# Attention scores from two exact 12-bit parts in float32r, two heads on the two halves of TensorE's array, causal masks still added by whole-array products

## The chip, the cores and the metric

One core of one Trainium2 chip runs the whole kernel as one program. The metric is the time of one execution on the device in microseconds. The engines are PE (TensorE, matrix products into PSUM), DVE (VectorE), ACT (ScalarE), POOL (GpSimd) and SP (SyncE, which issues the DMAs); they run side by side and meet at semaphores.

## The reference

The input x is (4, 1024, 128), all in float32. Two layers follow each other, each with a residual and a layer norm: a state-space mixer, and an attention with a mixture of experts behind it.

```python
x = L0_attn_x
x = _layernorm(x + _L0_attn_ref(x, ...))          # state-space mixer (a causal convolution per channel)
x = _layernorm(x + _L0_ffn_ref(x, ...))
# inside _L0_ffn_ref: 16 heads of 8 columns, T = 1024, B = 4
h = conv3(layernorm(x)); q, k, v = split(h @ attn_w)
q = q * cos + _rotate_half(q) * sin               # k likewise
scores = einsum('bqhd,bkhd->bhqk', q, k) / sqrt(8)
scores = where(causal, scores, -1e30)
y = einsum('bhqk,bkhd->bqhd', softmax(scores), v).reshape(B, T, C)
x = x + y @ proj_w
x = x + _moe(x, ...)       # the expert of the largest router logit, out of 4, chosen per token
```

## The kernel before

The order on each engine is written out by hand; semaphores join the engines.

*First stage* (`pe.Fori(0, 2)`, two batches a turn): the mixer, the first norms, the convolution and the products for q, k and v. DVE's `turn` (L1272 to L1276) rotates q and k into `tq`. To keep float32 exactness in bf16 products, each of q and k is then cut into three bf16 parts: ACT casts (L1010, L1012), POOL subtracts (L1546, L1550), and SP stores each part to DRAM (`q_parts`, `k_parts`, L498). ACT's copies of v into `v_all` (L1016) stand behind its casts. In the array's rows the parts are multiplied out, all nine pairs: q's 24 rows (three parts by eight columns) are staged three times over, each part of k three times, 72 rows, and from row 96 three rows of q carry minus the maximum, against ones in k.

*Staging.* `stage(b, g)` on SP (L507 to L514) loads the four heads of group g of batch b: one DMA for `qs` (a leading dimension of three copies, 576 KB), three for `ks` (three copies of 8 rows, 192 KB each), one that clears the rows of the maxima (24 KB). `max_rows` (L520) later writes those rows. The order on SP is: staging of groups 0 and 1, the loads of the experts' weights (`w_exp`, eight DMAs, 3 MB), staging of groups 2 and 3, then `max_rows` of group 0. DVE and POOL clear the tiles first (L1297, L1298, L1558).

*Attention.* For each of 16 groups (4 heads of 4 batches) there are two passes. Pass one finds each query's largest score, pass two has the scores again, turned, less that maximum, takes the exponential and weighs the values:

- `max_unit` (PE): one product per head into one of two banks (`ps`, L718), up to 512 keys for 128 queries. Where the unit holds the diagonal block, a product of the identity with `mask_q` adds -1e30 (L724). DVE reduces the unit (`reduce_unit`, L1306), and PE may refill the bank then. 38 units a group.
- After the last unit DVE combines (`combine`, L1311), PE turns the maxima (`turn_max`, L611 from `mx`), ACT negates (L1025), POOL cuts into three parts (`max_parts`, L1575 to L1581), SP writes the rows.
- `exp_unit` (PE): two or four heads a unit, one product a head into a pair of banks (L738), the diagonal with `mask_k` (L744); ACT takes the exponential (L1064). 20 units a group.
- `weigh` (PE): the values' products in float32 (L761), four heads at once on the four 32-column strips of the array, two f32 records per head; twelve groups of eight records a group of heads.

The two passes are interleaved. PE's `step(n)` has twenty iterations k: iterations 0 to 6 do the last seven exp units of group n-2, iterations 7 to 19 the first thirteen of group n-1, and beside each one or two max units of group n. One iteration is, in order:

```python
exp_unit(...)                       # then, in each iteration
max_unit(n, mb, g, done_m)
# turn_max at k == 1, turn_out at k == 5 and 12
weigh(...)                          # of the exp unit two iterations back; nothing after the first of two
if maxima and done_m < (k + 1) * NMU // NEU:
    max_unit(n, mb, g, done_m)      # the second max unit
```

The exp units of iterations 1 to 12 hold diagonal blocks, those of 13 to 19 and of 0 don't. *Last*, the rest of the layer and the experts (`beside`, then a loop over 36 tiles of tokens) follow.

Of the kernel before, what the change touches and what calls it, by code (L numbers as in the profile page):

```python
# [31 lines left out]
NB = 4  # L32
# [19 lines left out]
ONE_PAIR = float(np.array([0x3F803F80], np.uint32).view(np.float32)[0])  # L52
# [7 lines left out]
C_COS, C_SIN = 3 * P, 3 * P + T  # L60
# [16 lines left out]
def constants():  # L77
# [8 lines left out]
    d = n // NH  # L86
# [66 lines left out]
def place(n, heads, i):  # L153

    at = heads.index(i)
    per = 4 if n == 128 else 2 if n == 256 else 1
    return at // per, (at % per) * n


def layer_kernel(nc, const, x, log_a, b_w, c_w, d_vec, ln1_w, ln1_b, ln2_w, ln2_b, conv_w,  # L160
                 attn_w, proj_w, router_w, expert_wv, expert_proj, out):
    ctx = ExitStack()
    with ctx:
# [27 lines left out]
        ones = sb("ones", [32, P])  # L191
        zero3 = sb("zero3", [3, T], BF16)
# [36 lines left out]
        part = [[ra(f"part{k}_{j}", [P, T], BF16) for j in range(3)] for k in range(2)]  # L229
# [23 lines left out]
        for g in range(HG):  # L253
            qs.append(rb(f"qs{g}", [P, 4, T], BF16))
            ks.append(rb(f"ks{g}", [P, 4, T], BF16))
# [3 lines left out]
        mx = [rb(f"mx{n}", [P, 4, KT]) for n in range(2)]  # L259
        mxb = [rb(f"mxb{n}", [P, 4, 4]) for n in range(2)]  # L260
        m_neg = rb("m_neg", [32, P])
        m_res = rb("m_res", [32, P])
        m_part = [rb(f"m_part{j}", [32, P], BF16) for j in range(3)]
# [55 lines left out]
        q_parts = nc.dram_tensor("q_parts", (NB, 3, HD, NH, T), BF16, kind="Internal").ap()  # L319
        k_parts = nc.dram_tensor("k_parts", (NB, 3, HD, NH, T), BF16, kind="Internal").ap()  # L320
# [39 lines left out]
        s_cast1 = [sem(f"part1_ready{k}") for k in range(2)]  # L360
        s_rest1 = [sem(f"rest1_ready{k}") for k in range(2)]
        s_cast2 = [sem(f"part2_ready{k}") for k in range(2)]
        s_cast3 = [sem(f"part3_ready{k}") for k in range(2)]
# [5 lines left out]
        s_qclear = sem("last_query_slots_cleared")  # L369
# [6 lines left out]
        s_mg = sem("group_maxima_ready")  # L376
        s_mt = sem("maxima_transposed")
        s_mn = sem("maxima_negated")
        s_mpc = sem("max_part_steps")
        s_mp = sem("max_parts_ready")  # L380
# [52 lines left out]
        VC_CREDIT = ROPE_CREDIT = CAST3_CREDIT = 1  # L433
# [4 lines left out]
        STAGE = 16 * 5  # L438
        MROW = 16 * 3
# [26 lines left out]
        def _(sp):  # L466
# [25 lines left out]
            with sp.Fori(0, 2) as i:  # L492
                for u in range(2):
                    for k, dram in ((0, q_parts), (1, k_parts)):
                        for j, s, credit in ((0, s_cast1, 0), (1, s_cast2, 0), (2, s_cast3, CAST3_CREDIT)):
                            sp.wait_ge(s[k], 2 * i + u + 1 + credit)
                            dst = dram[2 * i + u].rearrange("j d h t -> j (d h) t")[j]
                            sp.dma_start(dst, part[k][j][:, :]  # L498
                                         ).then_inc(s_stored[k], 16)


            for k in range(2):
                sp.wait_ge(s_stored[k], 16 * 3 * (NB - 1) + STORED_CREDIT)
            def stage(b, g):
                q_g = q_parts[b].rearrange("j d h t -> (j d) (h t)")[:, 4 * g * T:4 * (g + 1) * T]
                k_g = k_parts[b].rearrange("j d h t -> (j d) (h t)")[:, 4 * g * T:4 * (g + 1) * T]
# [7 lines left out]
                sp.dma_start(qs[g][96:99, :, :], zero3[:, :].unsqueeze(1).broadcast_to([3, 4, T])  # L514
                             ).then_inc(s_stage[g], 16)

            def max_rows(n, g):
                sp.wait_ge(s_mp, n + 1)
                for j in range(3):
                    sp.dma_start(qs[g][96 + j:97 + j, :, :], m_part[j][:, :]).then_inc(s_mrow, 16)  # L520

            for g in range(HG):
                sp.wait_ge(s_clear, g + 1)
                if g >= 2:
                    sp.wait_ge(s_qclear, g - 1)
                stage(0, g)
                if g == 1:
                    for u in range(2):
                        sp.wait_ge(s_stored[u], 16 * 3 * NB + STORED_CREDIT)
# [77 lines left out]
        def _(pe):  # L607
# [102 lines left out]
            def max_unit(n, b, g, idx):  # L710
                t, k0, nk, heads, chunk = MAXU[idx]
                bank = MBANK + idx % 2
# [4 lines left out]
                for a, h in enumerate(heads):  # L717
                    last = mm(ps[:, bank, a * nk:(a + 1) * nk], qs[g][:, h, t * P:(t + 1) * P],  # L718
                              ks[g][:, h, k0:k0 + nk], start=(a == 0),
                              stop=(not diag), skip_group_check=True)  # L720
                if diag:
                    m = len(heads)
                    o = ps[:, bank, 0:m * nk].rearrange("p (h k) -> p h k", h=m)[:, :, nk - P:nk]
# [4 lines left out]
            def exp_unit(n, g, idx):  # L728
                half, j, q0, nq, heads = EXPU[idx]
                pair = 2 * (idx % 2)  # L730
# [4 lines left out]
                for h in heads:  # L735
                    bank, col = place(nq, heads, h)
                    first = col == 0
                    last = mm(ps[:, pair + bank, col:col + nq], ks[g][:, h, j * P:(j + 1) * P],  # L738
# [924 lines left out]
```

## Time and profile before

| | |
|---|---|
| median of three runs | 1029.73 us (1028.78 to 1031.35) |
| the profiled execution | 1025.02 us, its span 1023.2 us |
| PE, DVE, ACT, POOL busy | 79%, 60%, 44%, 18% of the span |
| first stage | to about 180 us |
| attention, from the first max unit to the last | about 200 to 743 us |
| DMA over the span | 45.5 MB, 43 GB/s to and from HBM |

The profile shows one execution. Times in its views are in us from the start of the span, mean durations in ns. A busy PE includes the time for which a product's result is under way, so the distance between the starts of two products that follow each other tells more of the rate than the duration of either. PEld is the load of the stationary operand, which may overlap the product before it.

### The profile page before, as it was taken

To read this page: it belongs to the slowest core of one execution; us is meant where nothing else is said; L and a number is where in the kernel's file an instruction comes from. 1 tells how busy PE (TensorE), PEld (TensorE's weight loads), DVE (VectorE), ACT (ScalarE), POOL (GpSimd) and SP (SyncE) were. 2 spreads that over 40 slices of the span, in tenths; PEclk is the share of its full clock that TensorE was granted. 3 is DMA by queue.
4 is the path that set the end of the run, shared out by engine and by line. 5 is a ranking of instruction groups with operands and counts; after the bars stand their busy time and mean duration, and the time that the engine had idled before them with its cause. 6 is when DMAs were issued, how large, how long until landed. Compare 5 with 4: busy or idle time off the path is not lost.

```text
span 1023.2 us, 16912 instructions
## 1 busy us (share of the span) xinstructions
PE 813.1 (79%) x5289; PEld 418.0 (41%) x5290; DVE 610.9 (60%) x1281; ACT 447.4 (44%) x586; POOL 188.6 (18%) x198
## 2 busy tenths in 40 slices
PE   1765965182999999998999989999978851999950
PEld 1633832020344443443344334434445451566640
DVE  5576477382777777776777767777733253233317
ACT  2123223000665656655665556556555420455533
POOL 5016217200000000000000000000003316122232
PEclk9979888556999999999999999999988755899985
DMA  3012002341010001100110011000000001111123
GB/s 113 1 42 103 21 0 113 101 150 73 1 49 36 26 39 49 50 28 24 49 49 29 27 46 48 27 26 1 2 3 21 22 18 54 30 43 43 41 82 103
DMA packets 27286, 45.54 MB, mean 45 GB/s; under 512 B 6304, under 2 KB 18768, under 8 KB 24912
## 3 DMA queue, kind: packets, MB, share of 16 engines
q1 hardware_dynamic: 25040, 40.14, 11.2%
q0 software_dynamic: 2176, 4.48, 1.4%
q8 instruction: 43, 0.70, 0.3%
q14 instruction: 27, 0.22, 0.1%
HBM read 30.42 MB, written 13.39 MB: 43 GB/s over the span
## 4 chain that ended last, share of the span: by engine, by line
PE 64%; DVE 13%; issue 8%; DMA 5%; POOL 5%; ACT 3%; SPq 1%; DVEq 0%; ACTq 0%; POOLq 0%
PE ps L761 15%; PE ps L718 14%; PE ps L738 10%; PE ps L917 6%; PE ps L611 5%; PE ps L935 3%; DVE mx L1306 3%; PE ps L744 3%; PE ps L724 3%; DVE mxb L1306 2%; DMA qs<-m_part 2%; DMA qs<-zero 2%; POOL h_sorted L1607 1%; POOL tr L1546 1%; PE ps L808 1%
## 5 line engine op out<-in xcount | busy, mean ns | idle before, releaser
L1064 ACT ACTIVATE pT<-ps 128x1024 f32<-128x1024 f32 (+1 forms) x320 | 299.9, 939 | 258.7 <-PE ps L744 166.5
L1306 DVE TENSOR_REDUCE mx<-ps 128x1 f32<-128x512 f32 (+3 forms) x432 | 276.6, 668 | 124.1 <-PE ps L724 68.8
L718 PE MATMUL ps<-ks,qs 128*128 128x512 bf16 (+3 forms) x768 | 236.2, 344 | 40.0 <-DMA qs<-zero 27.3
L738 PE MATMUL ps<-qs,ks 128*128 128x512 bf16 (+3 forms) x768 | 181.8, 333 | 25.7 <-DMA qs<-m_part 18.7
L761 PE MATMUL ps<-pT,vs 128*32 128x512 f32 (+3 forms) x1536 | 169.3, 515 | 0.0
L718 PEld LDWEIGHTS ps<-ks,qs 128*128 128x128 bf16 x768 | 70.2, 99 | 205.8 <-DVE mx L1306 106.9
L1306 DVE TENSOR_REDUCE mxb<-ps 128x1 f32<-128x384 f32 (+3 forms) x176 | 107.4, 638 | 36.2 <-PE ps L724 33.5
L738 PEld LDWEIGHTS ps<-qs,ks 128*128 128x128 bf16 x768 | 64.5, 99 | 92.9 <-ACT pT L1064 26.8
L724 PE MATMUL ps<-mask_q,ident_b 128*128 128x128 bf16 (+2 forms) x352 | 89.8, 255 | 0.0
L1575 POOL TENSOR_TENSOR m_part<-m_neg,ones 32x128 bf16<-32x128 f32 x16 | 7.1, 444 | 416.4 <-ACT m_neg L1025 416.4
L917 PE MATMUL ps<-w_exp,hT_t 128*128 x144 | 71.8, 623 | 1.3 <-ACT hT_t L1100 1.3
L1461 DVE TENSOR_TENSOR act_v<-ps,gate 128x512 f32<-128x512 f32 x36 | 24.9, 692 | 72.4 <-PE ps L917 72.4
L744 PE MATMUL ps<-mask_k,ident_b 128*128 128x128 bf16 (+2 forms) x352 | 60.8, 248 | 0.0
L761 PEld LDWEIGHTS ps<-pT,vs 128*32 128x32 f32 x1536 | 30.8, 109 | 52.2 <-issue 45.1
L1619 POOL DMA_INDIRECT y_rows<-y_row,y_id x36 | 34.5, 958 | 90.5 <-DVE y_row L1474 72.7
L744 PEld LDWEIGHTS ps<-mask_k,ident_b 128*128 128x128 bf16 x352 | 35.4, 101 | 26.7 <-issue 4.2
L1607 POOL DMA_INDIRECT h_sorted<-zz,dest x32 | 30.9, 966 | 73.7 <-DVE dest L1415 65.2
L685 PE MATMUL ps<-hc,w_qk 128*128 128x512 f32 x32 | 22.8, 850 | 25.0 <-DVE hc L1260 17.0
L1107 ACT ACTIVATE gate<-ps 128x512 f32<-128x512 f32 x36 | 21.5, 597 | 43.1 <-PE ps L917 43.1
L935 PE MATMUL ps<-w_exp,act_T 128*128 x288 | 38.2, 276 | 0.7 <-DVE y_row L1474 0.6
L724 PEld LDWEIGHTS ps<-mask_q,ident_b 128*128 128x128 bf16 x352 | 35.5, 101 | 5.0
L935 PEld LDWEIGHTS ps<-w_exp,act_T 128*128 128x128 f32 x288 | 35.0, 192 | 1.2 <-issue 1.2
(197 smaller groups left out, 852.3 us busy)
## 6 DMA issues: line engine op xcount, KB each, us to landing
qs<-q_parts SPq DMA_DIRECT2D x16, 576.0 KB
ks<-k_parts SPq DMA_DIRECT2D x48, 192.0 KB
q_parts<-part SPq DMA_DIRECT2D x12, 256.0 KB, 2.0
k_parts<-part SPq DMA_DIRECT2D x12, 256.0 KB, 2.0
h_row<-h_sorted SPq DMA_DIRECT2D x36, 64.5 KB, 1.8
xt<-in_L_attn_x_dram SPq DMA_DIRECT2D x4, 512.0 KB, 4.6
w_exp<-in_L_ffn_expert_wv_dram SPq DMA_DIRECT2D x4, 512.0 KB, 8.5
yg<-y_rows SPq DMA_DIRECT2D x4, 512.0 KB, 4.0
```

Of the source, the lines that this page charges most:

```text
L611: return nc.tensor.transpose(out_, in_, ident[0:k, 0:k])
L718: last = mm(ps[:, bank, a * nk:(a + 1) * nk], qs[g][:, h, t * P:(t + 1) * P], ks[g][:, h, k0:k0 + nk], start=(a == 0), stop=(not diag), sk ...
L724: last = mm(o, ident_b[:, :], mask_q[:, :].unsqueeze(1).broadcast_to([P, m, P]), start=False, stop=True, skip_group_check=True)
L738: last = mm(ps[:, pair + bank, col:col + nq], ks[g][:, h, j * P:(j + 1) * P], qs[g][:, h, q0:q0 + nq], start=first, stop=(not diag), skip_ ...
L744: last = mm(o, ident_b[:, :], mask_k[:, :].unsqueeze(1).broadcast_to([P, per, P]), start=False, stop=True, skip_group_check=True)
L761: last = mm(ps[VW * h:VW * h + VW, OBANK, q0 - 512 * half:512], vs[par][:, j, h, :], pT[u % 4][:, a * nq:(a + 1) * nq], start=(j == 0), st ...
L917: mm(ps[:, 2 * s2 + v, :], hT_t[s2][:, :], w_exp[:, e, v * DFF:(v + 1) * DFF], start=True, stop=True).then_inc(s_gv, 1)
L935: last = mm(ps[:, YBANK, 0:D], act_T[s2][:, f, :], w_exp[:, e, at:at + D], start=(f == 0), stop=(f == FT - 1))
L1064: A(dst, src, ACT.Exp, scale=SCALE).then_inc(s_ex, 1)
L1306: V.tensor_reduce(dst, ps[:, 6 + idx % 2, 0:m * nk].rearrange("p (h k) -> p h k", h=m), AX_X, ALU.max).then_inc(s_mr, 1)
L1607: G_.indirect_dma_start(out=h_sorted, out_offset=bass.IndirectOffsetOnAxis(ap=dest[:, b, r:r + 1], axis=0), in_=zz[b % 2][:, r, :], in_off ...
L1619: G_.indirect_dma_start(out=y_rows, out_offset=bass.IndirectOffsetOnAxis(ap=y_id[s4][:, 0:1], axis=0), in_=y_row[s4][:, :], in_offset=None ...
```

## The change

q and k are cut into two parts of 12 significant bits each (an AND with 0xFFFFF000, and the rest), kept as 32-bit numbers, and multiplied as `float32r`. Four pairs of parts make 32 rows of the array, two more carry the parts of the maximum, so a head takes 34 rows, and even heads stand on rows 0 to 33, odd heads on rows 64 to 97. The banks follow the half. The identity and the masks stay bf16 and use all 128 rows.

```diff
+F32R = mybir.dt.float32r
+HIGH = 0xFFFFF000
...
-            k = 4 if n == 128 else 2 if n == 256 else 1
-            out += [(t, 512 * chunk, n, tuple(range(h, h + k)), chunk) for h in range(0, 4, k)]
+            heads = ((0, 2), (1, 3)) if n <= 256 else ((0,), (1,), (2,), (3,))
+            out += [(t, 512 * chunk, n, h, chunk) for h in heads]
...
+def place(n, heads, h):
+    return h % 2, (h - heads[0]) // 2 * n
+def rows(h, k):
+    return slice(64 * (h % 2), 64 * (h % 2) + k)
+KR = 4 * HD
+KM = KR + 2
...
-            qs.append(rb(f"qs{g}", [P, 4, T], BF16))
+            qs.append(rb(f"qs{g}", [P, 2, T], F32R))
...
-                sp.dma_start(qs[g][0:72, :, :].rearrange("p h t -> p (h t)"),
-                             q_g.unsqueeze(0).broadcast_to([3, 24, 4 * T])
-                             ).then_inc(s_stage[g], 16)
-                for i in range(3):
-                    sp.dma_start(ks[g][24 * i:24 * i + 24, :, :].rearrange("p h t -> p (h t)"),
-                                 k_g[8 * i:8 * i + 8].unsqueeze(0).broadcast_to([3, 8, 4 * T])
+                for r in range(2):
+                    sp.dma_start(qs[g][64 * r:64 * r + KR, :, :].rearrange("p s t -> p (s t)").bitcast(F32),
+                                 q_g[g, r].unsqueeze(0).broadcast_to([2, 2 * HD, 2 * T])
                                  ).then_inc(s_stage[g], 16)
+                    for j in range(2):
+                        at = 64 * r + 2 * HD * j
+                        sp.dma_start(ks[g][at:at + 2 * HD, :, :].rearrange("p s t -> p (s t)").bitcast(F32),
+                                     k_g[g, r, j].unsqueeze(0).broadcast_to([2, HD, 2 * T])
+                                     ).then_inc(s_stage[g], 16)
+                    sp.dma_start(qs[g][64 * r + KR:64 * r + KM, :, :].bitcast(F32),
+                                 zero2[:, :].unsqueeze(1).broadcast_to([2, 2, T])
...
-                sp.wait_ge(s_mp, n + 1)
-                for j in range(3):
-                    sp.dma_start(qs[g][96 + j:97 + j, :, :], m_part[j][:, :]).then_inc(s_mrow, 16)
+                sp.wait_ge(s_mn, n + 1)
+                for r in range(2):
+                    sp.dma_start(qs[g][64 * r + KR:64 * r + KM, :, :].bitcast(F32),
+                                 m_neg[32 * r:32 * r + 32, :]).then_inc(s_mrow, 16)
...
-                    last = mm(ps[:, bank, a * nk:(a + 1) * nk], qs[g][:, h, t * P:(t + 1) * P],
-                              ks[g][:, h, k0:k0 + nk], start=(a == 0),
+                    last = mm(ps[:, MBANK + r, a * nk:(a + 1) * nk], qs[g][rows(h, KM), h // 2, t * P:(t + 1) * P],
+                              ks[g][rows(h, KM), h // 2, k0:k0 + nk], start=(a == 0),
...
-                    last = mm(ps[:, pair + bank, col:col + nq], ks[g][:, h, j * P:(j + 1) * P],
-                              qs[g][:, h, q0:q0 + nq], start=first, stop=(not diag), skip_group_check=True)
+                    last = mm(ps[:, pair + bank, col:col + nq], ks[g][rows(h, KM), h // 2, j * P:(j + 1) * P],
+                              qs[g][rows(h, KM), h // 2, q0:q0 + nq], start=(col == 0), stop=(not diag),
...
-                        A(part[k][0][:, :], tq[k][:, :], ACT.Copy).then_inc(s_cast1[k], 1)
-                        act.wait_ge(s_rest1[k], m + 1)
-                        A(part[k][1][:, :], tr[k][:, :], ACT.Copy).then_inc(s_cast2[k], 1)
...
+                    dve.wait_ge(s_sum[k], 2 * i + u + 1)
+                    dve.wait_ge(s_stored[k], 32 * (2 * i + u) + STORED_CREDIT)
+                    V.tensor_scalar(part[k][0][:, :].bitcast(U32), tq[k][:, :].bitcast(U32), HIGH, None,
+                                    ALU.bitwise_and).then_inc(s_high[k], 1)
...
-                V.tensor_tensor(mx[par][:, :, 4:8], mx[par][:, :, 4:8], mxb[par][:, :, :], ALU.max
-                                ).then_inc(s_mg, 1)
+                chain.link(V.tensor_tensor(mx[par][:, :, :, 4:8], mx[par][:, :, :, 4:8], mxb[par][:, :, :, :], ALU.max))
+                high, low = mxs[par][:, :, 0, :, :], mxs[par][:, :, 1, :, :]
+                chain.link(V.tensor_scalar(high.bitcast(U32), mx[par][:, :, :, :].bitcast(U32), HIGH, None,
+                                           ALU.bitwise_and))
+                V.tensor_tensor(low, mx[par][:, :, :, :], high, ALU.subtract).then_inc(s_mg, 1)
...
-                        G_.tensor_tensor(tr[k][:, :], tq[k][:, :], part[k][0][:, :], ALU.subtract
-                                         ).then_inc(s_rest1[k], 1)
-                        pool.wait_ge(s_rest1[k], m + 1)
-                        pool.wait_ge(s_cast2[k], m + 1)
-                        G_.tensor_tensor(part[k][2][:, :], tr[k][:, :], part[k][1][:, :], ALU.subtract
-                                         ).then_inc(s_cast3[k], 1)
+                        pool.wait_ge(s_high[k], m + 1)
+                        G_.tensor_tensor(part[k][1][:, :], tq[k][:, :], part[k][0][:, :], ALU.subtract
+                                         ).then_inc(s_low[k], 1)
```

With it go the following. There are 40 max units instead of 38: units of up to 256 keys hold the two heads of one half. POOL's `max_parts` and its clearing of `qs` go, and DVE's of `qs` too; `ks` is set to 1.0. The maximum is cut by DVE's AND and subtraction in `combine`. The exponential always reads the pair of banks, half of the elements from each. The weights' columns for q and k are put into another order by eight small copies on POOL instead of three, and the DRAM layout of the parts follows it. `weigh` only reads from other places in `pT`.

## Rows read from the trace of the kernel before

**Rows 1.** DVE timeline: start and duration in us, engine, line, operation, tiles, count.

```profile
277.04 0.18 DVE L1311 TENSOR_TENSOR mx<-mx,mxb 128x16 f32<-128x16 f32 x1
...
407.34 0.17 DVE L1311 TENSOR_TENSOR mx<-mx,mxb 128x16 f32<-128x16 f32 x1
...
439.87 0.17 DVE L1311 TENSOR_TENSOR mx<-mx,mxb 128x16 f32<-128x16 f32 x1
...
742.90 0.17 DVE L1311 TENSOR_TENSOR mx<-mx,mxb 128x16 f32<-128x16 f32 x1
```

**Rows 2.** Two stretches: length, busy PE, PEld, DVE, ACT, POOL; PEclk, DMA share, GB/s.

```profile
408.31:421.55 13.24, 13.24 (x117) 6.43 (x114) 9.58 (x17) 7.38 (x9) 1.72 (x4) 1.00 0.05 14
421.55:440.84 19.29, 18.75 (x135) 7.22 (x133) 15.09 (x27) 12.41 (x15) 0.45 (x1) 1.00 0.13 56
```

**Rows 3.** PE timeline within one step.

```profile
433.17 1.06 PE L761 MATMUL ps<-pT,vs 128*32 128x512 f32 x8
434.16 0.39 PE L718 MATMUL ps<-ks,qs 128*128 128x512 bf16 x1
434.39 0.59 PE L738 MATMUL ps<-qs,ks 128*128 128x512 bf16 x2
434.82 0.91 PE L718 MATMUL ps<-ks,qs 128*128 128x512 bf16 x2
...
436.36 1.07 PE L761 MATMUL ps<-pT,vs 128*32 128x512 f32 x8
```

**Rows 4.** DVE timeline, same stretch; in brackets the idle time before, its releaser.

```profile
434.59 1.94 DVE L1306 TENSOR_REDUCE mx<-ps 128x1 f32<-128x512 f32 x3 [0.63 <-PE ps L718]
```

**Rows 5.** Chain of work that ended last: start, duration in us, what.

```profile
180.09 0.96 SPq L507
...
183.38 16.57 DMA qs<-zero
...
235.14 19.76 DMA qs<-m_part
```

**Rows 6.** Stretches on SP: length, PEclk, DMA share of sixteen engines, GB/s.

```profile
215.00:218.00 3.00, 0.50 0.97 294
...
239.00:254.00 15.00, 0.50 0.18 77
420.00:434.00 14.00, 1.00 0.20 83
```

**Rows 7.** Groups of DVE instructions by form: count, busy us, mean ns, idle before.

```profile
L1298 DVE MEMSET ks<- 128x2048 f32 x4 | 7.1, 1765 | 1.5 <-issue 1.5
...
L1258 DVE TENSOR_SCALAR hc<-hT,vecs 128x1024 f32<-128x1024 f32 x4 | 3.0, 749 | 4.6 <-ACT hT L1001 4.6
```

**Rows 8.** ACT timeline, end of the first pass of the first stage.

```profile
101.89 2.04 ACT L1016 ACTIVATE v_all<-ps 128x512 f32 x4
```

**Rows 9.** DVE timeline, end of the first stage.

```profile
170.81 1.23 DVE L1276 TENSOR_TENSOR tq<-tq,tr 128x1024 f32<-128x1024 f32 x1
```

**Rows 10.** POOL timeline, end of the first stage.

```profile
177.33 2.13 POOL L1550 TENSOR_TENSOR part<-tr,part 128x1024 bf16<-128x1024 f32 x1 [1.23 <-ACT part L1012]
```

**Rows 11.** Timeline of all engines, around the start of a value group.

```profile
407.00 0.38 PE L724 MATMUL ps<-mask_q,ident_b 128*128 128x512 bf16 x1
407.31 0.16 PEld L761 LDWEIGHTS ps<-pT,vs 128*32 128x32 f32 x8 [0.26 <-issue]
```

**Rows 12.** PE timeline, around the turning of the maxima.

```profile
409.08 0.27 PE L724 MATMUL ps<-mask_q,ident_b 128*128 128x256 bf16 x1
409.19 0.27 PE L611 MATMUL ps<-cst,mx 128*32 128x128 f32 x1
409.30 0.38 PE L718 MATMUL ps<-ks,qs 128*128 128x256 bf16 x2
```

**Rows 13.** Groups of PE's weight loads by form.

```profile
L718 PEld LDWEIGHTS ps<-ks,qs 128*128 128x128 bf16 x768 | 70.2, 99 | 205.8 <-DVE mx L1306 106.9 <-DVE mxb L1306 50.3 <-issue 39.9
...
L935 PEld LDWEIGHTS ps<-w_exp,act_T 128*128 128x128 f32 x288 | 35.0, 192 | 1.2 <-issue 1.2
```

**Rows 14.** Chain of work that ended last, at the end of attention.

```profile
751.94 1.87 PE ps L761 x8
```

More of the change, by code:

```diff
@@ L59 @@
 C_IDENT, C_MASKQ, C_MASKK = 0, P, 2 * P
[L60 removed]
+C_COS = 3 * P
+C_SIN = C_COS + T
 C_DS = C_SIN + T
@@ L228, in layer_kernel @@
         tr = [ra(f"tr{k}", [P, T]) for k in range(2)]
-        part = [[ra(f"part{k}_{j}", [P, T], BF16) for j in range(3)] for k in range(2)]
+        part = [[ra(f"part{k}_{j}", [P, T]) for j in range(2)] for k in range(2)]
         st = [ra(f"st{u}", [P, CH, 6]) for u in range(2)]
@@ L258, in layer_kernel @@
         oT = [rb(f"oT{n}", [P, 512]) for n in range(2)]
[L259 to L263, printed above, removed]
+        mx = [rb(f"mx{n}", [P, 2, 2, KT]) for n in range(2)]
+        mxb = [rb(f"mxb{n}", [P, 2, 2, 4]) for n in range(2)]
+        mxs = [rb(f"mxs{n}", [P, 2, 2, 2, KT]) for n in range(2)]
+        m_neg = rb("m_neg", [64, P])
         rden = [rb(f"rden{n}", [P, 4, 4]) for n in range(2)]
@@ L359, in layer_kernel @@
         s_sum = [sem(f"qk_summed{k}") for k in range(2)]
[L360 to L363, printed above, removed]
+        s_high = [sem(f"high_part_ready{k}") for k in range(2)]
+        s_low = [sem(f"low_part_ready{k}") for k in range(2)]
         s_stored = [sem(f"parts_stored{k}") for k in range(2)]
@@ L711, in max_unit @@
                 t, k0, nk, heads, chunk = MAXU[idx]
-                bank = MBANK + idx % 2
+                r, m = heads[0] % 2, len(heads)
+                assert r == idx % 2
                 if idx == 0:
@@ L729, in exp_unit @@
                 half, j, q0, nq, heads = EXPU[idx]
-                pair = 2 * (idx % 2)
+                pair, m = 2 * (idx % 2), len(heads) // 2
                 if idx == 0:
@@ L736, in exp_unit @@
                     bank, col = place(nq, heads, h)
-                    first = col == 0
-                    last = mm(ps[:, pair + bank, col:col + nq], ks[g][:, h, j * P:(j + 1) * P],
-                              qs[g][:, h, q0:q0 + nq], start=first, stop=(not diag), skip_group_check=True)
+                    last = mm(ps[:, pair + bank, col:col + nq], ks[g][rows(h, KM), h // 2, j * P:(j + 1) * P],
+                              qs[g][rows(h, KM), h // 2, q0:q0 + nq], start=(col == 0), stop=(not diag),
+                              skip_group_check=True)
                 if diag:
-                    per = 4 if nq == 128 else 2 if nq == 256 else 1
-                    for bank in range(len(heads) // per):
-                        o = ps[:, pair + bank, 0:per * nq].rearrange("p (h q) -> p h q", h=per)[:, :, 0:P]
-                        last = mm(o, ident_b[:, :], mask_k[:, :].unsqueeze(1).broadcast_to([P, per, P]),
+                    for r in range(2):
+                        o = ps[:, pair + r, 0:m * nq].rearrange("p (h q) -> p h q", h=m)[:, :, 0:P]
+                        last = mm(o, ident_b[:, :], mask_k[:, :].unsqueeze(1).broadcast_to([P, m, P]),
                                   start=False, stop=True, skip_group_check=True)
@@ L1023, in negate_max @@
                 if not first:
-                    act.wait_ge(s_mp, n)
-                A(m_neg[:, :], ps[0:32, 5, 0:P], ACT.Copy, scale=-1.0).then_inc(s_mn, 1)
+                    act.wait_ge(s_mrow, MROW * n)
+                A(m_neg[:, :], ps[0:64, 5, 0:P], ACT.Copy, scale=-1.0).then_inc(s_mn, 1)
             def copy_out(n, half):
@@ L1057, in exp_unit @@
                 w = nq * len(heads)
-                if nq == 384:
-                    src = ps[:, pair:pair + 2, 0:nq]
-                    dst = pT[k % 4][:, 0:w].rearrange("p (h q) -> p h q", h=2)
-                else:
-                    src = banks(pair, 2)[:, 0:w]
-                    dst = pT[k % 4][:, 0:w]
-                A(dst, src, ACT.Exp, scale=SCALE).then_inc(s_ex, 1)
+                A(pT[k % 4][:, 0:w].rearrange("p (r q) -> p r q", r=2), ps[:, pair:pair + 2, 0:w // 2],
+                  ACT.Exp, scale=SCALE).then_inc(s_ex, 1)
             def step(n, tail=True, head=True, at=None):
@@ L1568, in values @@
                                ).then_inc(s_vst, 1)
[L1570 to L1581 removed]
             values(0, 0, 0)
             values(1, 0, 1)
[L1585 to L1589 removed]
+            for g in range(2, HG):
+                pool.wait_ge(s_pv, NEU * (g - 1) + PV_CREDIT)
+                values(g, 0, g)
             with pool.Fori(1, NB) as b:
```

125 lines of the change are left out of this document (42 added, 83 removed).

## The prediction

> **What bounds the kernel now.** I read the page first, then the DVE timeline, to cut the attention stage into steps. One step handles four heads of one batch; its end is the small instruction that combines the maxima. Two in a row stand 32.53 us apart, and fourteen such steps lie between the first and the last shown [rows 1].
>
> Next the busy times of the two parts of one step [rows 2]. In the first, 13.24 us with eight of the twenty iterations, PE is busy all the time and DVE 9.58 us: PE sets the pace. In the second, 19.29 us, PE and DVE (15.09 us) pace each other. The PE and DVE timelines show how [rows 3, 4]. A group of value products (L761) takes 0.99 us (433.17 to 434.16); the next score product starts as it ends, its reduction 0.43 us later, three reductions run back to back at 0.65 us each, two banks deep, and 3.19 us after the first group the next begins. The pieces of that loop are the value group, the first score product's latency, two reductions and the last score product. The two exp products of 434.39 to 434.82 (0.43 us, so 0.21 each for 512 columns) lie beside it.
>
> Last, the chain of waits before the steps. PE waits 16.57 us for the first staging of q and k, and 19.76 us for the first rows of maxima [rows 5]. The staging behind the second wait moves at 77 GB/s on 0.18 of the sixteen DMA engines, one in a step at 83 on 0.20, which is three engines; while the experts' weights load it is 294 GB/s on 0.97 [rows 6]. In the code the staging copies have a leading dimension of three copies, the weights' loads one of 128 partitions, so I read three copies as three engines, 26.7 GB/s each.
>
> **Before the steps: q and k.** ACT's two casts and POOL's two subtractions per tensor become one AND on DVE and one subtraction on POOL. The AND is not in the trace. Its nearest rows are a DVE operation with a scalar on as many elements, 0.75 us [rows 7], and one of two tensors, 1.23 us [rows 9]; I take 0.85 with its wait, 1.3 as the other end. In the first pass of the loop one AND stands in DVE's path ahead of a convolution and the others fit into DVE's waits for PE: +0.85. But the copies of v no longer queue behind ACT's casts. They end at 103.9 now [rows 8]; without the casts the last follows v's products, which follow DVE's last turn, at about 98.9. The second pass starts 5.0 us earlier, the 0.85 included. In the second pass DVE's last sum, which ends at 172.0 [rows 9], then ends at 172.0 - 5.0 + 0.85 = 167.9; the AND ends at 168.75 and POOL's one subtraction (2.13) at 170.9, against 179.5 now [rows 10]. The first staging is issued at about 171.3 instead of 180.1 [rows 5]. The clearing of ks (1.77 us [rows 7]) begins with the end of the AND and lies beside that subtraction; q needs none any more. If it didn't fit, it would cost its own 1.8 us at most.
>
> **Before the steps: staging.** A group moved 1.20 MB (576 + 576 + 24 KB by the code). At three engines that is 15 us, and four groups with the weights' 7.4 us on each engine give 67.6 of the 74.8 us from the issue at 180.1 to the maxima's landing at 254.9; 7.2 are latency. After the change a group is 1.08 MB, but every broadcast has two copies in front. On two engines at 26.7 GB/s, 53 together, it takes 20.3 us. Four groups: 81.2 + 7.4 + 7.2 = 95.8. The maxima's rows, queued behind them, land at 171.3 + 95.8 = 267.1: **+12.2 us**. Step 0 starts at 171.3 + 19.9 + 5.3 = 196.5, not 199.95, and hides in that wait, whatever its products cost. The Trainium skill, page "DMA: Bandwidth & Descriptors", section "Why a DMA increments its semaphore by 16 and not by 1", says that a copy uses the largest number of engines up to 16 that divides the slowest dimension of both sides. The three engines of the trace agree; by the rule this change gets two. In the steps 20.3 us still fit into 32.5.
>
> **In the steps, what gets cheaper.** The two heads of an exp product can run on the two halves at once. That such parts of the array do run at once is seen in the value group, eight f32 products of 512 columns in 0.99 us. That a float32r product streams as fast as bf16 is not shown. The ends are 0.21 us per 512 columns (bf16) and 0.43 (one f32 record in the value group); I take the lower, since a product that keeps 12 bits of its operands, as the split demands, resembles one short product and not the two records of an f32 one. In the first part the eight exp units save 5 x 0.21 + 2 x 0.16 (384 columns) + 0.11 = 1.5 us. Score products for the maxima stay one head at a time: no saving. POOL's four steps for the rows of maxima go; PE asks for the rows only after seven exp units of the step before, and its chain shows that wait once, before the steps, so nothing. DVE's two new small operations and 40 reductions instead of 38 fall into its waits for PE (3.7 us in the first part, 4.2 in the second); uncovered they would cost 0.6 (two of 0.17, as the combining [rows 1], and the starts of the reductions).
>
> **In the steps, what gets dearer.** Each diagonal block goes from half-array scores to a whole-array mask and back. What a change of the array's shape costs is seen around the value groups [rows 11]: a mask of 512 columns starts at 407.00, must have streamed by 407.21, and the group's weights load at 407.31, 0.10 late; the group's eight products stream 4 x 0.213 = 0.85 us but hold PE 0.99, 0.14 late. The other end is nothing: between masks and the turning of the maxima, also 128*32 but at one position, there is no gap (0.11 for 256 columns) [rows 12]. I take the value groups, 0.12, as they change the array's division and the turning need not. The skill, page "TensorEngine Tiling (Array Packing)", section "Key Properties", says that a change of tiling mode drains TensorE; it sides with the first row, without a price.
>
> I count the changes from the order of the iterations. An iteration whose exp unit and both score units are diagonal has six, five where a value group stands between, two where only the exp unit is diagonal. First part: 3 x 6 + 3 x 5 + 2 x 2 = 37, 37 x 0.12 = 4.4; less 1.5, less 0.2 for a score unit that moves out: **+2.7 us** a step. Second part: about 30, of which ten lie on the loop with DVE or where PE alone paces: **+1.2**. Fourteen steps give 54.6, the last thirteen iterations of the first step 1.4: **+56**. The two steps at the end without maxima have cheaper exp products and as many changes: nothing, within 4. The stage of the experts is untouched.
>
> **Sum.** On the profiled execution: 1025.0 + 12.2 + 56 = 1093.2. The median shown is 4.7 above that execution; I forecast 1098.
>
> **The rivals.**
> - Changes of shape are free, as in [rows 12]. Then PE's part falls by 1.5 to 1.7 a step, the part paced with DVE stays, -25 over all: 1025.0 + 12.2 - 25 = 1012, on the median's scale **1017, faster**. It decides below about 0.03 us a change. For it: the gapless row. Against: every row of a divided array has the gap.
> - Dearer changes: the stationary load of 32-bit data, 192 ns against 99 for bf16 [rows 13], is laid bare after each drain, and the second head waits for its own. About 0.1 more at the 33 changes into half arrays and 0.1 at each exp unit, partly under DVE: about 8 a step, 115 in all: **1157**.
> - Float32r streams at f32's 0.43 per 512 columns. Exp products save nothing (+1.5 and about 1 in the second part), the 48 score products lengthen by 7.7 a step, some 4 to 5 of it uncovered: 10.5 a step, 150 in all: **1192** (more at two records a product).
> - The staging isn't narrowed to two engines but spread. Then the maxima's rows no longer wait: first landing at 180, the 35.2 us between the two waits [rows 5], two for the rows' way: 217 instead of 255, -38: 1025.0 - 38 + 56 = 1043, **1048**. Against it, the share of 0.18.
>
> **The numbers.** Forecast 0.43, free changes 0.26, dearer changes 0.15, spread staging 0.10, slow float32r 0.06. The forecast's own range, 0.08 to 0.16 a change, is 1072 to 1124. The range over cases runs from 1008, inside the free case, to 1160, which takes in the dearer one; left out are slow float32r and the free case's lower part. A difference under 0.3% (about 3 us) can't be told from none. Faster: the free case, but for its edge, and spread staging with cheap changes, 0.27. Within 0.3%: 0.04. Slower: 0.69.
>
> **What would show it.** Right: a step of about 36.4 us; PE busy throughout its first part; loads of the mask's identity that begin 0.1 us after the scores have streamed; two score products of one exp unit starting together; staging at about 53 GB/s on 0.125 of the engines for 20 us; PE's wait for the maxima ending near 267. Wrong: masks that follow scores without a gap; a 512-column float32r product spaced by 0.43; staging on more engines. What could also upset it is TensorE's clock: in the steps it is granted in full, 1.00 [rows 2], with PE nearly always busy, while in the long wait before them it is 0.50 [rows 6]; if longer gaps bring it down inside the steps, a value group takes 1.87 [rows 14] and the time is that of the dearer case or above.

## The result, and the profile after

The changed kernel takes 1518.16 us (median of four runs, 1513.24 to 1520.84) against 1029.34 us: 1.474 times as long, with an interval of 1.469 to 1.479. The forecast was 1098, its range 1008 to 1160. The direction was right, the size far off.

The page of the profiled execution (1513.24 us, span 1511.4), its busy times and its row of the granted clock over 40 slices:

```profile
PE 1300.2 (86%) x5353; PEld 611.0 (40%) x5354; DVE 644.3 (43%) x1351; ACT 435.1 (29%) x570; POOL 139.9 (9%) x133
...
PEclk9888755555555555555555555555555567759995
```

From the sixth slice to the thirty-second the clock is at five tenths, its lower level of 1.2 GHz, though PE is busy. Stretches show it exactly; the columns are those of [rows 2], which had 1.00:

```profile
255.00:270.00 15.00, 0.00 (x0) 0.00 (x0) 0.00 (x0) 0.00 (x0) 0.00 (x0) 0.50 0.12 51
309.18:374.65 65.47, 64.98 (x250) 26.16 (x249) 26.64 (x48) 20.00 (x24) 0.45 (x1) 0.50 0.05 18
570.19:635.73 65.54, 65.05 (x250) 26.17 (x249) 26.68 (x47) 20.07 (x24) 0.45 (x1) 0.50 0.05 18
```

The first row is the wait for the maxima (the staging's share and rate are for later), the others are two whole steps: 65.5 us instead of 32.53 [rows 1], PE busy for 65 of them, at half its clock. The DVE timeline, the operation that ends a group's maxima:

```profile
309.18 0.19 DVE L1309 TENSOR_TENSOR mxs<-mx,mxs 128x32 f32<-128x32 f32 x1
...
1230.17 0.19 DVE L1309 TENSOR_TENSOR mxs<-mx,mxs 128x32 f32<-128x32 f32 x1
```

Fourteen steps lie between them: 921.0 us, where before they took 465.9 (277.04 to 742.90 [rows 1]; two of them are 37.3 and 38.0 long, not 32.53 like the rest), **+455.1**. Up to the first of the two it is 309.18 against 277.04, **+32.1**. Behind the second the spans have 281.2 and 280.3 left, +0.9. The sum, 488.1, is the difference of the spans (1511.4 and 1023.2). What remains is how much of it is the clock and how much the work.

The PE timeline of one stretch, to be laid beside [rows 3]:

```profile
703.46 0.40 PE L729 MATMUL ps<-mask_q,ident_b 128*128 128x256 bf16 x1
703.78 1.93 PE L767 MATMUL ps<-pT,vs 128*32 128x512 f32 x8
705.65 0.69 PE L724 MATMUL ps<-ks,qs 34*128 34x128 f32 x2
706.26 0.40 PE L729 MATMUL ps<-mask_q,ident_b 128*128 128x256 bf16 x1
706.59 0.80 PE L742 MATMUL ps<-qs,ks 34*128 34x512 f32 x2
707.32 0.40 PE L748 MATMUL ps<-mask_k,ident_b 128*128 128x128 bf16 x2
707.64 0.80 PE L724 MATMUL ps<-ks,qs 34*128 34x256 f32 x2
```

The value group holds PE 1.87 us (703.78 to 705.65) where it held 0.99. The two heads of the exp unit at 706.59 do run at once: at one column a cycle of 1.2 GHz 512 columns are 0.43 us, and both have passed and the mask has started 0.73 us after the first began. So 0.30 of the 0.73 is the way out of the halves; behind the masks, 0.21 of streaming, the next pair starts 0.32 after their start, 0.11 for the way back. This diagonal unit pays 0.41 us for leaving and coming back. There are 36 such units in a step (24 max units, 12 exp units), so I estimate 14.8 us.

### The profile page after: what moved, and what is told of

Same layout as the page of the kernel before. It is cut to its first block, busy times and chain, and to the rows that moved or that the text cites. A ratio compares the mean times of both kernels' runs of the same rounds, so it can differ in the third digit from the quotient of the medians.

```text
span 1511.4 us, 17056 instructions
## 1 busy us (share of the span) xinstructions
PE 1300.2 (86%) x5353; PEld 611.0 (40%) x5354; DVE 644.3 (43%) x1351; ACT 435.1 (29%) x570; POOL 139.9 (9%) x133
## 4 chain that ended last, share of the span: by engine, by line
PE 77%; DVE 7%; SPq 5%; issue 4%; DMA 3%; ACT 2%; POOL 2%; DVEq 0%; ACTq 0%; POOLq 0%
PE ps L724 22%; PE ps L767 18%; PE ps L742 11%; PE ps L729 6%; PE ps L748 5%; PE ps L924 4%; PE ps L616 4%; PE ps L942 2%; SPq L516 2%; PE ps L690 2%; DVE mx L1300 1%; DMA qs<-m_neg 1%; SPq L537 1%; POOL h_sorted L1579 1%; DVE hc L1253 1%
## 5 line engine op out<-in xcount | busy, mean ns | idle before, releaser
L1300 DVE TENSOR_REDUCE mx<-ps 128x1 f32<-128x512 f32 (+2 forms) x448 | 289.1, 652 | 487.9 <-PE ps L729 252.3
L724 PE MATMUL ps<-ks,qs 34*128 34x512 f32 (+3 forms) x768 | 445.5, 644 | 39.5 <-DMA qs<-zero 31.0
L724 PEld LDWEIGHTS ps<-ks,qs 34*128 34x128 f32 x768 | 207.1, 298 | 348.8 <-issue 221.6
L742 PE MATMUL ps<-qs,ks 34*128 34x512 f32 (+3 forms) x768 | 277.9, 622 | 29.4 <-DMA qs<-m_neg 25.1
L767 PE MATMUL ps<-pT,vs 128*32 128x512 f32 (+3 forms) x1536 | 281.6, 826 | 0.0
L1300 DVE TENSOR_REDUCE mxb<-ps 128x2 f32<-128x256 f32 (+2 forms) x192 | 115.7, 602 | 134.8 <-PE ps L729 132.3
L742 PEld LDWEIGHTS ps<-qs,ks 34*128 34x128 f32 x768 | 126.5, 295 | 73.6 <-issue 28.7
L729 PE MATMUL ps<-mask_q,ident_b 128*128 128x128 bf16 (+1 forms) x384 | 124.2, 323 | 0.0
L748 PE MATMUL ps<-mask_k,ident_b 128*128 128x128 bf16 (+1 forms) x384 | 87.9, 331 | 0.0
L616 PE MATMUL ps<-cst,oT 128*128 128x128 f32 x128 | 33.8, 417 | 5.2 <-DVE o_all L1317 5.2
```

Source lines behind the costliest of these rows:

```text
L616: return nc.tensor.transpose(out_, in_, ident[0:k, 0:k])
L724: last = mm(ps[:, MBANK + r, a * nk:(a + 1) * nk], qs[g][rows(h, KM), h // 2, t * P:(t + 1) * P], ks[g][rows(h, KM), h // 2, k0:k0 + nk], ...
L729: last = mm(o, ident_b[:, :], mask_q[:, :].unsqueeze(1).broadcast_to([P, m, P]), start=False, stop=True, skip_group_check=True)
L742: last = mm(ps[:, pair + bank, col:col + nq], ks[g][rows(h, KM), h // 2, j * P:(j + 1) * P], qs[g][rows(h, KM), h // 2, q0:q0 + nq], start ...
L748: last = mm(o, ident_b[:, :], mask_k[:, :].unsqueeze(1).broadcast_to([P, m, P]), start=False, stop=True, skip_group_check=True)
L767: last = mm(ps[VW * h:VW * h + VW, OBANK, q0 - 512 * half:512], vs[par][:, j, h, :], pT[u % 4][:, at:at + nq], start=(j == 0), stop=(j == ...
```

## The experiments

The runs below are single executions, but for the two that are given with their ratio to the kernel before (ten and four).

Three theories of the clock were set against each other. A: products on 34 rows leave TensorE at its lower level however busy the records show it. B: the changes of the array's shape do, by the empty time that each leaves. C: the type float32r does. The first four runs:

**Bare streams of products.** No attention; each stream is one loop such as

```python
for i in range(200):      # f32r halves; others: bf16, 64 rows, one half only, whole array, with masks
    r = slice(64 * (i % 2), 64 * (i % 2) + 34)
    mm(ps[:, i % 2, :], wr[r, :], xr[r, :], start=True, stop=True)
```

> Only streams of products, ten after one another with idle time between them, no attention at all. Theory A (thin use): products on 34 rows of the array, whatever their type, leave TensorE at its lower level (granted clock 0.50, 512 columns every 0.43 us), products on all 128 rows bring it to 1.00 (every 0.21 us). Theory B (empty time): every unbroken stream reaches 1.00, also the 34-row ones, and only the streams with a whole-array mask after each pair stay at 0.50. Theory C (the type): the float32r streams stay at 0.50, also on 128 rows, and the bf16 ones reach 1.00, also on 34 rows.

Measured: stretches inside seven of the streams (length, busy PE, PEld, DVE, POOL, then the clock), in order bf16 on 34-row halves, float32r on 34-row halves, float32r on one 34-row half, float32r on 64-row halves, bf16 whole-array pairs with masks, float32r 34-row pairs with whole-array masks, and, last, a value group in turn with four float32r 34-row pairs:

```profile
86.00:110.00 24.00, 23.49 (x112) 7.80 (x106) 0.00 (x0) 0.00 (x0) 0.50 0.00 1
146.00:170.00 24.00, 23.80 (x112) 18.00 (x110) 0.00 (x0) 0.00 (x0) 0.50 0.00 1
206.00:230.00 24.00, 24.00 (x57) 18.20 (x55) 0.00 (x0) 0.00 (x0) 0.50 0.00 0
250.00:271.00 21.00, 21.00 (x186) 17.82 (x186) 0.00 (x0) 0.00 (x0) 0.99 0.00 1
361.00:366.00 5.00, 4.95 (x38) 2.79 (x37) 0.00 (x0) 0.00 (x0) 1.00 0.00 0
426.00:450.00 24.00, 24.00 (x93) 9.61 (x92) 0.00 (x0) 0.00 (x0) 0.50 0.00 0
...
550.00:570.00 20.00, 20.00 (x164) 7.43 (x160) 0.00 (x0) 0.00 (x0) 1.00 0.00 1
```

All streams are busy from end to end. On 34 rows the clock stays at 0.50 with bf16 as with float32r, with nothing between the products; on 64 rows of each half the same float32r products run at 0.99, and 200 take 24.4 us instead of 43.0. So C falls, and so does B's claim that every unbroken stream reaches 1.00; A holds for a stream of nothing else. The three streams on all 128 rows that are not shown (bf16, float32r, value groups) reach 1.00. The last row sets a limit to A and B: 34-row pairs and a change of shape twice in 2.98 us, but with value groups for 1.85 us of it (starts at 533.80, 535.65 and 536.78 in the PE timeline), run at 1.00. The rates settle another point: 100 pairs of float32r products of 512 columns in 24.4 us are 0.24 us a pair, the slow start included, so float32r streams at bf16's pace and the two of a pair run at once.

**The change with one part altered.** The masks left out (keys behind the query then count too); the masks added by two 64-row products on the half that holds the scores; all score products over the whole array, which adds up the two heads of the two halves and so gives another output, with zeros in the queries' other rows.

```diff
-                diag = k0 + nk == P * (t + 1)                                  # masks left out (exp units alike)
+                diag = False
...
-                    last = mm(o, ident_b[:, :], mask_q[:, :]...)                # masks on the half
+                    for c in range(2):
+                        last = mm(o, ident_b[rows(r, 64), c, :], mask_q[rows(r, 64), c, :]...)
...
-    return slice(64 * (h % 2), 64 * (h % 2) + k)                               # whole array
+    return slice(0, 128)
```

> The changed kernel without its mask products (diagonal blocks are left unmasked), so that the half-array products follow each other. A: the clock stays at 0.50 in the steps, a step loses the masks and their changes only (65.5 - 14.5 - 6.8 = 44 us), the whole about 1200 us. B: the clock goes to 1.00, a step is about 32 us, the whole about 1035 us. C: as A.

> The changed kernel with each mask added by two products of 64 rows on the half that holds the scores. A: clock 0.50, a step about 50 us, the whole about 1280 us. B: clock 1.00, a step of 31 to 33 us, the whole 1020 to 1050 us. C: as A.

> The changed kernel with every score product over all 128 rows (the two heads of the two halves are then added up, so the output is another), type and masks as they are: no change of the array's shape at a mask, no two heads at once. A: clock 1.00, a step of 32 to 34 us, the whole about 1055 us. B: the same. C: clock 0.50, a step near 60 us, the whole about 1430 us.

Measured: 1223.06, 1286.29 and 1102.73 us. One step of each, in three fences:

```profile
347.19:392.43 45.24, 43.45 (x205) 18.98 (x201) 25.54 (x47) 19.89 (x24) 0.46 (x1) 0.50 0.06 25
```

```profile
359.35:412.24 52.89, 52.12 (x301) 26.30 (x297) 26.55 (x47) 20.01 (x24) 0.45 (x1) 0.50 0.06 22
```

```profile
334.59:370.92 36.33, 36.24 (x254) 20.26 (x257) 26.06 (x48) 19.90 (x24) 0.46 (x1) 1.00 0.08 32
```

Without any mask, so with no change of shape but at the value groups and the turnings, the clock is still at 0.50; the step is 20.2 us shorter, near the 21.6 that are the 14.8 of the changes and the masks' own streaming together (64 blocks of 128 columns, 6.8 us at 1.2 GHz). With masks on the halves nine of the fourteen steps are at 0.50 to 0.53 and 52 to 56 us long, but one is at 0.57 and four at 0.73 to 0.75 (41 to 44 us). Over the whole array it is 1.00 in twelve of the fourteen, 0.92 and 0.96 in the others. That agrees with A, except that the level of half masks is not fixed; the whole array, without changes too, would also agree with B. The whole array came out 48 us above what was expected of it. Its second step ends at 298.70 (before 277.04), its step is 3.8 longer, and 21.7 + 14 x 3.8 = 75 of the 77.7 between the spans. Most of the 21.7 is the wait for the maxima, which ends at 274.5 (before 254.9), as in the changed kernel (272.9); that the 3.8 are the loads of 32-bit data, 0.19 us instead of 0.10, is likely but not shown.

**Filled rows.** To part clock and changes, products over 64 rows of a half with zeros in the queries' rows 34 to 63, first with the masks as they were, then with masks on the halves, then with the staging as plain transfers too. The last edit was also put alone into the kernel before.

```diff
-                    last = mm(..., qs[g][rows(h, KM), h // 2, ...], ks[g][rows(h, KM), h // 2, ...])
+                    last = mm(..., qs[g][rows(h, 64), h // 2, ...], ks[g][rows(h, 64), h // 2, ...])
...
-                    sp.dma_start(qs[g][64 * r:64 * r + KR, :, :]..., q_g[g, r].unsqueeze(0).broadcast_to([2, 2 * HD, 2 * T]))
+                    for c in range(2):
+                        sp.dma_start(qs[g][64 * r + 16 * c:64 * r + 16 * c + 16, :, :]..., q_g[g, r])
```

> The changed kernel with every score product taken over 64 rows of its half instead of 34 (rows 34 to 63 of the queries' tile set to zero once, 7 us of VectorE at the start of which some 4 fall ahead of the first staging); the masks stay whole-array products. Theory A (products on 34 rows keep TensorE at its lower clock): the granted clock in the attention steps is 1.00, and what stays is the price of the changes of array shape at full clock, 39 to 40 us a step instead of 65.5, and the later start, so 1140 to 1180 us. Theory B (the changes themselves, empty time between products, keep the clock down): the clock stays at 0.50 and the time at 1500 to 1530 us.

> The same with the masks as two 64-row products on the half that holds the scores, so that no diagonal unit changes the array's shape. Theory A with dear changes: clock 1.00, a step of 28 to 33 us, 980 to 1050 us, and the difference to the run before it is what the masks' changes cost at full clock (100 to 150 us). If the changes are cheap at full clock, the difference is under 40 us. Theory B: the clock also comes back here, since only the value products still change the shape.

> The run before it, and the staging of queries and keys as plain transfers without the broadcast (14 a group instead of 8). If two copies in one transfer keep it on two DMA engines, plain transfers move at over twice the 52 to 54 GB/s, the first group lands within 10 us of its issue, the maxima's rows of the second group no longer wait some 21 us, and the time falls by 12 to 25 us: 960 to 1030 us, faster than the kernel before or level with it. If the path of the memory is the limit, the share of the DMA engines rises but not the rate, and the time stays.

> The kernel before with its staging as plain transfers without the broadcast (12 and one for zeros instead of 5 a group), and nothing else. If three copies in one transfer keep it on three engines at 77 to 83 GB/s, the first attention step starts at about 187 us instead of 200 and the maxima's rows land with it: 1000 to 1020 us. If staging is hidden or limited by the memory: 1027 to 1032 us.

Measured: 1283.71, 1068.01, 1029.25 (ratio to before 0.9988, interval 0.9964 to 1.0012) and 1007.95 us (0.9787, 0.9766 to 0.9809). The first is what neither theory expected, the second lies above its 980 to 1050, and the third gains 38.8 on the second where 12 to 25 were expected. Filled rows with whole-array masks, one step and most of another:

```profile
441.73:482.22 40.49, 39.09 (x253) 17.50 (x249) 26.27 (x47) 20.14 (x24) 0.45 (x1) 1.00 0.07 29
526.90:586.90 60.00, 58.18 (x246) 23.35 (x245) 26.75 (x48) 19.84 (x23) 0.46 (x1) 0.60 0.05 20
```

The same instructions take 40.5 us at 1.00 and 60 at a mean of 0.60: neither theory alone. The clock came back, but not for good. It fell between 511 and 514 us in a row of diagonal units, behind a wait of 0.46 us for DVE:

```profile
508.00:511.00 3.00, 3.00 (x27) 1.08 (x25) 1.75 (x5) 1.05 (x2) 0.00 (x0) 1.00 0.13 55
511.00:514.00 3.00, 2.54 (x18) 1.33 (x17) 2.37 (x5) 2.07 (x3) 0.00 (x0) 0.96 0.13 55
514.00:517.00 3.00, 3.00 (x13) 0.86 (x13) 1.69 (x3) 1.60 (x2) 0.00 (x0) 0.50 0.13 55
```

With masks on the halves as well, a step:

```profile
399.96:433.50 33.54, 31.18 (x304) 16.86 (x297) 25.46 (x48) 20.01 (x24) 0.45 (x1) 1.00 0.09 34
```

The clock holds here and in eight more of the fourteen steps, though PE is less busy than in any run above, 31.2 of 33.5 us; in three it is 0.95 (35.0 us), and 0.87 and 0.88 in the two that are also longer in the kernel before. The four runs make a square of the two edits (step in us, its clock):

| | whole-array masks | masks on the halves |
|---|---|---|
| 34 rows | 65.5, 0.50 | 52.9 at 0.50; 40.9 at 0.75 |
| 64 rows | 40.5 at 1.00; up to 63 where it falls | 33.5 at 1.00; 35.0 at 0.95 |

At full clock the whole-array masks cost 40.5 - 33.5 = 7.0 us a step more than masks on the halves; what is left of the change, 33.5, is 1.0 above the kernel before. Over all fourteen steps it is 488.7 us against 465.9, 22.8 more. With equal staging the packed heads thus still lose: 1029.25 against 1007.95 us, 2.1%, of which the fourteen steps, in the profiled executions, make 487.9 against 466.3.

**Plain transfers.** In the kernel before they bring 21.8 us (1007.95 against 1029.75, the median of the same batch). Its chain of waits then has, where [rows 5] had 16.57 and 19.76:

```profile
187.63 11.44 DMA qs<-zero
...
232.14 5.17 DMA qs<-m_part
```

While the first lasts (186 to 200 us), 0.81 of the DMA engines are busy, but only at 123 GB/s; in the kernel before the same stretch has 0.39 and 119. So this wait gains little and ends at 199.1, not at 187 as expected; the transfer that ends it, the zeros' rows, is issued behind the twelve others. The gain is the second wait: it ends at 237.3 instead of 254.9, with 0.82 of the engines and 200 GB/s between 211 and 221 us, where groups 2 and 3 are issued, against the 0.18 and 77 of [rows 6]. To see the same in the changed kernel, the edit alone:

> The changed kernel with its staging as plain transfers without the broadcast, and nothing else: the clock stays at 0.50 in the steps and these stay at 65.5 us. If what the later front costs is the two engines' staging alone, the time falls by as much as it did between the two runs with half masks (39 us): 1470 to 1490 us. If part of that was the clock's return, less: 1490 to 1510 us.

Measured 1487.99 us, 30 less than the median and 25 less than the profiled execution, with steps of 65.5 as in the changed kernel; the second step's maxima end at 277.7 instead of 309.2 (the six that are missing from these 31 are lost in and behind the steps):

```profile
277.73 0.19 DVE L1310 TENSOR_TENSOR mxs<-mx,mxs 128x32 f32<-128x32 f32 x1
```

**What a change of shape costs.** Streams again, which wait for nothing.

> No attention, only six streams of products that wait for nothing: a pair of 64-row halves of 512 columns with two whole-array masks (60 times); the same pair with masks on the halves (60); a pair of 34-row halves with masks on the halves (60); a pair of 256 columns with whole-array masks (60); one 64-row half of 384 columns with one whole-array mask (100); the same with its mask on the half (100). If the changes of shape alone bring the clock down, the first, fourth and fifth stream run at 0.50, some 1.05 us for a pair of 512 columns. If it takes the waits for VectorE beside them, as in the run with filled rows where the level fell and rose within the attention, these streams stay at 1.00, and a pair takes 0.50 to 0.55 us with whole-array masks against 0.32 to 0.35 with half masks: 0.15 to 0.20 us a round of two changes. The pair of 34-row halves with half masks lies at 0.50 or between, since the masks fill 64 rows.

Five stretches: 64-row pairs of 512 columns with whole-array masks; with half masks; pairs of 256 with whole-array masks; single halves with whole-array masks; with half masks.

```profile
36.00:66.00 30.00, 30.00 (x116) 11.90 (x114) 0.00 (x0) 0.00 (x0) 1.00 0.00 1
...
90.00:108.00 18.00, 18.00 (x266) 11.67 (x262) 0.00 (x0) 0.00 (x0) 1.00 0.01 2
...
220.00:243.00 23.00, 23.00 (x111) 11.60 (x110) 0.00 (x0) 0.00 (x0) 0.50 0.00 1
...
300.00:344.00 44.00, 44.00 (x106) 20.52 (x105) 0.00 (x0) 0.00 (x0) 0.50 0.00 0
...
368.00:380.00 12.00, 12.00 (x206) 8.87 (x204) 0.00 (x0) 0.00 (x0) 1.00 0.01 3
```

The third and the fourth are at 0.50 with 64 rows and no wait at all; the fifth, with nothing but the masks changed, is at 1.00. The first row says 1.00, but a pair with its masks takes 1.05 us there (starts at 39.83, 40.89 and 41.94 in the PE timeline), just what it takes on 34 rows at 0.50, so for this first stream of the run I go by the durations. With half masks a pair takes 0.41. B is thus right as well, in the first form of the expectation: changes of shape as frequent as in these streams keep the lower level without any wait. The 34-row pairs with half masks are at 0.50 too.

To measure the change at full clock, each group was put behind six whole-array products; the clock is then 1.00 in the stretches shown:

> No attention, six streams of 30 groups, each group six whole-array bf16 products of 512 columns, which keep the clock at 1.00, and then: (1) two more whole ones and two masks; (2) a pair of 64-row bf16 halves and two whole-array masks; (3) the same pair in float32r; (4) one more whole one and a mask; (5) one 64-row bf16 half and a mask; (6) the same in float32r. At full clock the streaming alone takes 1.81, 1.60, 1.60, 1.55, 1.55 and 1.55 us a group. If a change of shape drains the array and costs the 0.12 of the prediction whatever the type, (2), (3), (5) and (6) come out at 0.24 above that. If the 32-bit load is laid bare behind each drain, the theory of the dearer changes, (3) and (6) lie 0.05 to 0.15 above (2) and (5), and the round trip in float32r is the 0.30 us that the attention run with filled rows showed at full clock.

PE timeline, the starts of pairs in bf16, 1.835 us apart on average, and of pairs in float32r:

```profile
99.99 0.39 PE L275 MATMUL ps<-xb,wb 64*128 64x512 bf16 x2
...
101.82 0.39 PE L275 MATMUL ps<-xb,wb 64*128 64x512 bf16 x2
...
103.66 0.39 PE L275 MATMUL ps<-xb,wb 64*128 64x512 bf16 x2
...
175.80 0.50 PE L249 MATMUL ps<-xr,wr 64*128 64x512 f32 x2
...
177.74 0.49 PE L249 MATMUL ps<-xr,wr 64*128 64x512 f32 x2
```

The latter are 1.94 apart. The groups with a whole-array pair take 1.84; less the 0.213 of one product, since the two of a pair on halves run at once, that is 1.627, so the way out and back costs 0.21 us in bf16 and 0.31 in float32r. With a single product the groups take 1.565 (whole array), 1.775 (one half, bf16) and 1.89 (one half, float32r): 0.21 and 0.325. So 0.21 is there whatever the type, and float32r adds 0.1; that fits the 32-bit load laid bare, 192 ns against 99 [rows 13].

## Why the prediction was wrong

**Clock: the step that failed.** Every price of the sum was taken at the full clock of [rows 2], "with PE nearly always busy", and the clock stood only in the last paragraph as what could upset it. PE is busy for 65.0 of 65.5 us, and the clock is at 0.50. Two things each keep it there in streams without a wait: products on 34 rows, and frequent changes between halves and whole array. The square shows both in the kernel: with both removed the step is 33.5 us at 1.00, with one removed it is 0.50 to 0.62 in some steps and higher in others. The paragraph's reading "if longer gaps bring it down" came near the second and missed the first, which needs no gap. Its number for a value group, 1.87 [rows 14], is what the group takes. Of the +455 in the fourteen steps I estimate 14 x (40.5 - 32.5) = 112 at full clock, by the step of filled rows; the other 343 are the clock, the dearer changes at its lower level (0.41 us instead of 0.31) included. Of the 32 us ahead of these steps 18 are the front (below), and 14 are clock and changes in the step behind the wait, which the runs do not part. The Trainium skill, page "TensorE: Matmul & The Clock Gate", section "What's actually happening", ties the gate to how busy PE has been; these rows do not agree, as far as busy means the busy time that a profile shows.

**Price of a change: mis-sized.** The gaps at the value groups [rows 11] gave 0.12 a change, 0.24 for out and back. In bf16 it is 0.21; in float32r 0.31 to 0.325. The value groups load 32 columns, the score products 128 of 32 bits, so the nearest row had the drain and not the load, if the load is what float32r adds. The rival of the dearer changes had both, from [rows 13], and its +8 a step, 115 in all, is what filled rows show at full clock (8.0 and 112). The sum's +3.9 a step was 5.6 for changes less 1.7 saved; measured are 7.0 for the masks' changes, against masks on the halves, and +1.0 for all the rest, so the saving did not show either. The Trainium skill's rule, page "TensorEngine Tiling (Array Packing)", section "Key Properties", that a change of tiling mode drains TensorE, agrees with the 0.21 in bf16.

**Free changes, slow float32r: refuted.** The change between halves and whole array is not free (0.21 or 0.31 us out and back), and at full clock a pair of float32r products of 512 columns takes 0.24 us, not 0.43. The two heads do run at once. In the step that gains nothing that shows: the diagonal pair loses it to the change, and with half masks the step is 33.5 us.

**Front: mechanism right, size short.** The AND takes 0.69 us and POOL's subtraction 2.35:

```profile
168.32 0.69 DVE L1272 TENSOR_SCALAR part<-tq 128x1024 uint32<-128x1024 uint32 x1
```

The subtraction ends at 171.45 (170.9 forecast), and SP's first staging waits for a store of parts until 173.2 in the chain of waits (171.3 forecast). The staging is on 0.12 of sixteen engines at 51 GB/s, the two engines forecast. The wait for the maxima in the chain of waits:

```profile
251.85 21.02 DMA qs<-m_neg
```

It ends at 272.9 where 267.1 was forecast: +18.0 instead of +12.2. The first product starts at 200.08, not 196.5, 3.6 late. The staging thus took 4 us more than worked out, and the issue 2. The fourth rival's 38 us for spread staging counts from the kernel before, where plain transfers brought 21.8. That they take 38.8 off the run with half masks (1068.0 to 1029.3) only looks like it: there the wait for the maxima ends at 275.3, 20 us later than before.

**Open.** Why filled rows with whole-array masks hold 1.00 through some whole steps and fall in others with the same instructions; the runs show where it fell, not what decides it. From the fourth of the fourteen steps on the lengths recur every four steps, one batch: 40.5, 44.9, 59.8 and 63.0 us. Nor do they show why 34-row products reach 0.75 in some steps with half masks, or whether the two faults have one cause in common.

## What to carry to other kernels

Where a change uses fewer rows of the array or alternates its shape, put TensorE's clock into the sum as a term with both levels, and look at it first in the result: here it was some 343 of 488 us. Zeros in unused rows together with masks on the halves brought the clock back, zeros alone only in part; a small side product such as a mask belongs on the same part of the array as the product that it joins. Packing two heads side by side was a loss even with both: it drew level with the kernel before only by the plain transfers, which help that kernel as well. The best version measured keeps the old products and only takes the copies out of its staging transfers, 1007.95 us: a leading dimension of two or three copies kept a transfer on as few engines.

## What the runs showed of the hardware that was not expected

- A stream of 34-row products, busy from end to end, stays at 0.50 (200 products in 43 us); the same on 64 rows of each half runs at 0.99 (24.4 us).
- Streams of 64-row products that alternate with whole-array masks stay at 0.50 without any wait (pairs of 256 columns and single halves by the record, pairs of 512 by their 1.05 us); with masks on the halves they run at 1.00 (0.41 us a pair of 512).
- Four 34-row pairs in turn with a value group on all 128 rows run at 1.00.
- PE was busier at the lower clock (99% of a step) than at the full one (93% with filled rows and half masks).
- A change out of and back into halves costs 0.21 us in bf16 and 0.31 in float32r at full clock, 0.41 in float32r at the lower one.
